# A recommendation tower in one core: a group turned and projected in one step, four u banks, and a last round in pieces

### What does this kernel compute?

```python
x = layer_norm(dense_t @ Wd.T, gd, bd)
y = layer_norm(einsum('bnd,ed->bne', sparse_t, Ws), gs, bs)      # u below
y = layer_norm(einsum('bne,pn->bep', y, Wsi), gsi, bsi)          # y below
T = concatenate([x[:, None, :], swapaxes(y, 1, 2)], axis=1)      # 33 rows of 128
Z = einsum('bnd,bmd->bnm', T, T)
out = layer_norm(Z[:, TRIL_I, TRIL_J] @ Wl.T, gl, bl)            # the layer; 384 columns are used
h = concatenate([out[:, :384], zeros, dense_t], axis=1)
h = maximum(h @ W_top1 + b_top1, 0.0)
h = maximum(h @ W_top2 + b_top2, 0.0)
return h @ W_top3
```

### What does the change do?

u gets two pairs of banks in place of one and y one pair in place of two. Projection moves from step s+1 into step s, mixing from s+2 to s+1, pairs from s+3 to s+2. The other stages of TensorE (turn of the pairs, layer, top layers) move between a step's turn and its projection and use their own bank. VectorE's transposes of z write the 8x8 squares that the layer reads directly; the copies that packed them are gone, and the weights' order follows. In the last round the layer's norm, its transposes and the top layers are done chunk by chunk on ScalarE and VectorE, and the stages of the round before it run inside the last steps.

```diff
-MIX = 2
-PAIR = MIX + 1
+MIX = 1
+PAIR = 2
-TURN_Z = PAIR + GROUPS, PAIR + GROUPS + 1
-TURN_PAIRS = {TURN_Z[1] + 1: (0, 1), TURN_Z[1] + 2: (2, 3), TURN_Z[1] + 3: (4,)}
-LAYER = {at + 1: chunks for at, chunks in TURN_PAIRS.items()}
-STATS = max(LAYER) + 1
+TURN_Z = {GROUPS + 1: Z_ORDER[:3], GROUPS + 2: Z_ORDER[3:]}
+TURN_PAIRS = {GROUPS + 2: (4,), GROUPS + 3: (0, 1, 2, 3)}
+LAYER = {GROUPS + 4: (4, 2), GROUPS + 5: (3, 0, 1)}
+STATS = GROUPS + 5
...
-        ps_u = ps("ps_u", [128, 2, GT, E])
-        ps_y = ps("ps_y", [128, 2, 2, 512])
+        ps_u = ps("ps_u", [128, 2, 2, GT, E])
+        ps_y = ps("ps_y", [128, 2, 512])
...
             def project(g):
                 pe.wait_ge(emb_copied, g + 1)
-                wait(pe, u_scaled, g)
...
             def mix_features(g):
                 pe.wait_ge(u_scaled, g + 1)
-                wait(pe, y_shifted, g - 1)
+                wait(pe, y_shifted, g)
...
+            def step(s):                       # TensorE
+                turn_gathers(s)
+                other_stages(s)
+                project(s)
+                if live(s - MIX):
+                    mix_features(s - MIX)
+                if live(s - PAIR):
+                    pairs(s - PAIR)
...
-            top1(LAST - 1, (0, 1, 2, 3))
-            turn_pairs(LAST, (0, 1, 2, 3), ps_y[:, 0, 0, :])
-            turn_pairs(LAST, (4,), ps_y[:, 0, 1, :])
-            for c in range(CHUNKS):
-                pe.wait_ge(zt_copied, len(TURN_PAIRS) * LAST + c // 4 + 1)
-                interaction_layer(LAST, (c,), ps_y[:, 1, 0, :])
-            top2(LAST - 1)
-            late_top1(DENSE_K)
-            turn_layer(LAST, ps_y[:, 0, 0, :])
+            s = STEPS - 1
+            turn_gathers(s)
+            mix_features(s - 1)
+            project(s)
+            pairs(s - 2)
+            other_stages(s)
+            mix_features(s)
+            pairs(s - 1)
+            other_stages(s + 1)
+            late_top1_dense((0, 1))
+            pairs(s)
+            other_stages(s + 2)
+            for n, chunks in enumerate(LATE_TURNS[:2]):
+                turn_pairs(LAST, chunks, late_turn_bank(n))
+            pe.wait_ge(zt_copied, len(TURN_PAIRS) * LAST + 1)
+            interaction_layer(LAST, LATE_TURNS[0], ps_y[:, 1, :])
             pe.wait_ge(h2_ready, LAST)
+            turn_pairs(LAST, LATE_TURNS[2], late_turn_bank(2))
...
             def step(s):                       # ScalarE
                 if live(s):
                     copy_gathers(s)
                 for r, chunks in due_of(s, TURN_PAIRS):
-                    copy_pairs(r, chunks[0] // 2, chunks, ps_u[:, 1, 2:4, :].rearrange("p a b -> p (a b)"))
...
-                if live(s - 1):
-                    square_u(s - 1)
-                    root_u(s - 1)
+                    copy_pairs(r, 0 if chunks == (4,) else 1, chunks, ps_p[:, :])
+                if live(s):
+                    square_u(s)
+                    root_u(s)
+                if due(s, RELU1) and live(s):
+                    relu1(round_at(s, RELU1))
+                if live(s - MIX):
+                    square_y(s - MIX)
                 if due(s, STATS):
                     root_l(round_at(s, STATS))
...
                 if live(s - MIX):
                     root_y(s - MIX)
...
             def turn_z(r, part):               # VectorE
...
+                    nc.vector.transpose(z_rows(part), z_raw[:, :, 1 + 8 * part:9 + 8 * part].rearrange(
+                        "p b j -> p j b")).then_inc(z_ready, 1)
...
             def step(s):                       # VectorE
+                if live(s - MIX):
+                    shift_y(s - MIX)
+                if live(s):
+                    invert_u(s)
+                    scale_u(s)
+                if live(s - MIX):
+                    sum_y(s - MIX)
                 if due(s, STATS):
                     stats_l(round_at(s, STATS), ps_p[:, :])
+                for r, parts in due_of(s, TURN_Z):
+                    for part in parts:
+                        turn_z(r, part)
                 if live(s - MIX):
+                    invert_y(s - MIX)
+                    scale_y(s - MIX)
```

More of the change, by code:

```diff
@@ L38 @@
 TOPK = (USED + DD) // 128
-MIX = 2
-PAIR = MIX + 1
+MIX = 1
+PAIR = 2
 STEPS = ROUNDS * GROUPS
-TURN_Z = PAIR + GROUPS, PAIR + GROUPS + 1
-TURN_PAIRS = {TURN_Z[1] + 1: (0, 1), TURN_Z[1] + 2: (2, 3), TURN_Z[1] + 3: (4,)}
-LAYER = {at + 1: chunks for at, chunks in TURN_PAIRS.items()}
-STATS = max(LAYER) + 1
+LAST = ROUNDS - 1
+SQUARES = [(jb, ib) for jb in range(P // 8) for ib in range(jb, P // 8)]
+Z_AT = [SQUARES.index((jb, jb)) - jb for jb in range(P // 8)]
+Z_ORDER = 3, 2, "sums", 1, 0
+Z_PARTS = len(Z_ORDER)
+Z_READY = 5, 5, 4, 4, 3
+TURN_Z = {GROUPS + 1: Z_ORDER[:3], GROUPS + 2: Z_ORDER[3:]}
+TURN_PAIRS = {GROUPS + 2: (4,), GROUPS + 3: (0, 1, 2, 3)}
+LATE_TURNS = (4,), (2, 3), (0, 1)
+LAYER = {GROUPS + 4: (4, 2), GROUPS + 5: (3, 0, 1)}
+FIRST, FINAL = LATE_TURNS[0][0], LATE_TURNS[-1][-1]
+STATS = GROUPS + 5
 TURN_L = STATS + 1
 TOP1 = {TURN_L + 1: (0, 1), TURN_L + 2: (2, 3)}
[L50 to L53, removed]
+RELU1 = TURN_L + 2
+TOP2 = RELU1 + 1
 def group_tiles(q):
@@ L200, in dlrm_tower @@
                              "l_turned", "lt_ready"))
-        late_h1_mm, late_h1_ready, late_h2_mm, late_h2_ready = (
-            sem(n) for n in ("late_h1_mm", "late_h1_ready", "late_h2_mm", "late_h2_ready"))
         h1_mm, h1_ready, h2_mm, h2_ready, out_mm, out_copied, stored = (
             sem(n) for n in ("h1_mm", "h1_ready", "h2_mm", "h2_ready", "out_mm", "out_copied", "stored"))
+        lt_part = [sem(f"lt_part{c}") for c in range(USED // 128)]
+        late_h1_mm, late_h2_mm = sem("late_h1_mm"), sem("late_h2_mm")
+        h1_part = [sem(f"h1_part{c}") for c in range(H1 // 128)]
+        h2_part = [sem(f"h2_part{c}") for c in range(H2 // 128)]
         def wait(eng, s, n):
@@ L240, in z_cols, with z_rows, z_of_sums, late_turn_bank @@
             return slice(at, at + P + 1)
-        def h1_bank(c):
[L244 to L252, removed]
+        def z_rows(jb):
+            whole = z[:, :]
+            return bass.AP(whole.tensor, whole.offset + 64 * Z_AT[jb], [list(whole.ap[0]), [8, 8], [64, P // 8], [1, 8]])
+        def z_of_sums():
+            whole = z[:, :]
+            at = 64 * SQUARES.index((2, 2)) + 32
+            return bass.AP(whole.tensor, whole.offset + at, [list(whole.ap[0]), [128, 2], [8, 4], [1, 4]])
+        def h1_bank(c):
+            return (ps_u[:, 1, 0, 0, :], ps_u[:, 1, 1, 0, :], ps_y[:, 0, 0:BT], ps_z[:, 0:BT])[c]
+        def late_turn_bank(n):
+            return (ps_u[:, 0, 0, :, :], ps_u[:, 0, 1, :, :], ps_p[:, :].rearrange("p (k e) -> p k e", e=E))[n].rearrange(
+                "p k e -> p (k e)")
+        def late_bank(c):
+            return (ps_u[:, 0, 0, 0, :], ps_u[:, 0, 1, 0, :], ps_p[:, 0:BT])[c]
         LAYER_K, DENSE_K = tuple(range(USED // 128)), tuple(range(USED // 128, TOPK))
@@ L419, in turn_layer, with late_turn_layer @@
                 mm.then_inc(l_turned, 1)
+            def late_turn_layer():
+                for c in range(USED // 128):
+                    pe.wait_ge(l_scaled, LAST + c + 1)
+                    nc.tensor.transpose(late_bank(c), l_norm[:, 128 * c:128 * (c + 1)], identity[:, :]).then_inc(l_turned, 1)
             def top1(r, chunks):
@@ L452, in late_top1 @@
                 for c in chunks:
[L453 to L459, removed]
+                    for k in DENSE_K:
+                        nc.tensor.matmul(h1_bank(c), w_top1[:, k, 128 * c:128 * (c + 1)],
+                                         dense[:, k - USED // 128, BT * LAST:BT * ROUNDS], start=(k == DENSE_K[0]), stop=False)
@@ L461, in late_top2, with late_top1 @@
+            def late_top1():
+                for k in LAYER_K:
+                    pe.wait_ge(lt_part[k], 1)
+                    for c in range(H1 // 128):
+                        mm = nc.tensor.matmul(h1_bank(c), w_top1[:, k, 128 * c:128 * (c + 1)], l_t[:, k, :], start=False,
+                                              stop=(k == LAYER_K[-1]))
+                        if k == LAYER_K[-1]:
+                            mm.then_inc(late_h1_mm, 1)
             def late_top2():
                 for k in range(H1 // 128):
-                    pe.wait_ge(late_h1_ready, k + 1)
+                    pe.wait_ge(h1_part[k], 1)
@@ L474, in output, with other_stages @@
                 mm.then_inc(out_mm, 1)
-            def step(s):
-                if live(s):
-                    turn_gathers(s)
+            def other_stages(s):
                 for r, chunks in due_of(s, TURN_PAIRS):
-                    pe.wait_ge(u_scaled, min(s - 1, STEPS))
-                    turn_pairs(r, chunks, ps_u[:, 1, 2:4, :].rearrange("p a b -> p (a b)"))
-                if live(s - 1):
[L483 to L487, removed]
+                    if chunks != (4,):
+                        pe.wait_ge(zt_copied, len(TURN_PAIRS) * r + 1)
+                    elif r > 0:
```

(139 more changed lines are left out.)

96 lines of the change are left out of this document (39 added, 57 removed).

### What did one profiled run look like?

One profiled execution on the slowest core, in us unless ns is written; L12 is line 12 of the kernel. 1 busy time (PEld: TensorE's weight loads), 2 busy tenths in 40 slices (PEclk: granted clock), 3 DMA queues, 4 the chain that ended last, 5 costly groups with the idle time before them and its releaser, 6 DMA issues.

```text
span 194.1 us, 5540 instructions
## 1 busy us (share of the span) xinstructions
PE 154.2 (79%) x2144; PEld 119.9 (62%) x2144; DVE 126.1 (65%) x294; ACT 100.6 (52%) x416; POOL 102.0 (53%) x108
## 2 busy tenths in 40 slices
PE   0265898998776788995999899866989991598994
PEld 0253787445556677554799767665978651494873
DVE  2632965598897885488877877877897688700300
ACT  3013455466776555367854766857557752303152
POOL 1777777777777777777777777878200000000000
PEclk9995555899996555799669999969999999579999
DMA  4533617411111111111011101111000000000000
GB/s 96 165 88 57 269 30 279 148 31 32 27 30 27 29 23 30 27 32 27 25 25 30 32 21 30 26 25 29 19 3 0 3 0 3 0 0 0 3 0 0
DMA packets 5302, 8.37 MB, mean 43 GB/s; under 512 B 2400, under 2 KB 3100, under 8 KB 5021
## 3 DMA queue, kind: packets, MB, share of 16 engines
q0 software_dynamic: 3328, 3.41, 8.0%
q1 hardware_dynamic: 1949, 4.61, 7.3%
HBM read 8.01 MB, written 0.00 MB: 41 GB/s over the span
## 4 chain that ended last, share of the span: by engine, by line
PE 44%; DVE 20%; issue 13%; ACT 11%; POOL 8%; DMA 3%; SPq 0%; DVEq 0%; ACTq 0%
POOL emb L295 8%; PE ps_y L383 7%; PE ps_p L429 6%; PE ps_u L371 6%; DVE y_var L814 5%; PE ps_z L397 5%; DVE rows L824 4%; PE ps_p L411 4%; ACT u_sq L578 3%; DVE y L807 3%; PE ps_p L440 3%; PE ps_u L360 3%; PE ps_y L411 2%; ACT y_sq L592 2%; DVE y_rstd L818 2%
## 5 line engine op out<-in xcount | busy, mean ns | idle before, releaser
L295 POOL DMA_INDIRECT emb<-tbl,idx x104 | 101.8, 979 | 35.1 <-issue 30.8
L383 PE MATMUL ps_y<-wsi,u_norm 64*128 64x96 f32 (+3 forms) x512 | 39.5, 304 | 0.0
L383 PEld LDWEIGHTS ps_y<-wsi,u_norm 64*128 64x128 f32 x512 | 38.8, 228 | 0.8 <-DVE u_norm L799 0.8
L807 DVE SCALAR_TENSOR_TENSOR y<-ps_y,vec,shift 128x512 f32<-128x512 f32 x32 | 23.9, 747 | 13.3 <-PE ps_y L383 13.1
L578 ACT ACTIVATE u_sq<-ps_u 128x128 f32<-128x128 f32 x104 | 27.8, 291 | 0.1
L572 ACT COPY emb_t<-ps_u 128x256 f32<-128x256 f32 (+1 forms) x32 | 10.7, 333 | 33.0 <-PE ps_u L371 23.2
L360 PE MATMUL ps_u<-identity,emb 128*128 128x128 f32 x52 | 13.8, 334 | 15.6 <-issue 12.0
L592 ACT ACTIVATE y_sq<-y 128x512 f32<-128x512 f32 x32 | 20.0, 624 | 11.6 <-DVE y L807 11.5
L397 PE MATMUL ps_z<-rows 128*32 128x33 f32 x1024 | 16.7, 213 | 11.0 <-DVE rows L824 11.0
L371 PE MATMUL ps_u<-ws_c,emb_t 64*128 64x128 f32 x208 | 24.3, 351 | 0.0
L814 DVE TENSOR_REDUCE y_var<-y_sq 128x16 f32<-128x512 f32 x32 | 21.7, 679 | 2.4 <-ACT y_sq L592 2.4
(11 more groups left out here) (105 smaller groups left out, 168.4 us busy)
## 6 DMA issues: line engine op xcount, KB each, us to landing
emb<-tbl,idx POOLq DMA_INDIRECT x104, 2.4
wl<-wl_chunks SPq DMA_DIRECT2D x1, 1280.0 KB
w_top<-w SPq DMA_DIRECT2D x1, 1280.0 KB, 6.2
dense<-dense_t SPq DMA_DIRECT2D x1, 512.0 KB, 4.4
w_top<-w SPq DMA_DIRECT2D x1, 512.0 KB, 3.6
pick<-picks SPq DMA_DIRECT2D x1, 255.0 KB, 2.6
wsi_raw<-wsi_rows SPq DMA_DIRECT2D x1, 208.0 KB, 2.5
wd<-wd_t SPq DMA_DIRECT2D x1, 128.0 KB, 2.5
```

Source lines behind the costliest of these rows:

```text
L295: pool.indirect_dma_start(emb[:, k, :], None, tbl, bass.IndirectOffsetOnAxis(ap=idx[:, g:g + 1], axis=0),).then_inc(gathered[q], 16)
L383: mm = nc.tensor.matmul(ps_y[:, g % 2, w, lo:hi], u_norm[rows_of, tile, :], wsi[rows_of, tt, b0:b1, :], start=(n == 0), stop=(n == len(par ...
L807: nc.vector.scalar_tensor_tensor(y[:, g % 2, :, :].rearrange("e (w b) p -> e w (b p)", w=2), y_bank(g), col("gs"), shift[:, :, :].rearrang ...
```

### How long did it take before?

| | |
|---|---|
| median of 3 runs | 195.98 us (195.95 to 198.95) |
| the profiled execution | 195.89 us, span 194.1 us, mean granted TensorE clock 0.851 |
| busy share of the span | TensorE 79%, VectorE 65%, ScalarE 52%, GpSimd 53% |
| TensorE busy from 95 to 115 us | 19.02 of 20 us |
| TensorE busy from 155 to 168.6 us | 6.99 of 13.6 us |
| first top layer of two rounds, one after the other | begins at 99.38 and at 135.80 us, 36.4 us apart |
| last pairs end, end of the span | 166.48 and 194.1 us |

### What was predicted before the run?

A ring from projection to projection through VectorE and ScalarE, plus other stages, was to set a round of 41 to 42 us: about 18 us lost in the loop, 12 won in the tail, net 6 slower, 201 us (188 to 212).

### Did it help?

The edit cost 16.9% of the run time.

The changed kernel takes 229.51 us, the kernel before 196.52 us beside it: 1.169 times as long (95% interval 1.161 to 1.177). The forecast was 201 us, 188 to 212. Some executions fall into a slower state; ratios here are of executions outside it, the times of a whole kernel medians of all.

What follows compares the result with a forecast made beforehand.

Steps and rivals of the forecast that it cites:

- The ring: Project, mix, shift y, scale u, sum and root y, copy, next project: about 4.75 us a step, 37 us a round.
- the round "at 41 to 42 us": Eight steps, with layer and top stages waiting in the ring: 41 to 42 us, 5.5 us more than before.
- the loop: The rounds of steps before the tail: about 18 us lost over some 3.25 rounds.
- The tail: Last pairs to end: 15 to 16 us instead of 27.6, about 12 won by moved top layers and norm in pieces.
- The way to the other side: Other stages fill TensorE's wait: round near 37 us, 3 us lost, tail's 12 remain, 187 us; faster had 0.25.

Runs made afterwards that it cites:

- the kernel with both rings open: Changed kernel with other stages behind the pairs, next group's turn also behind the pairs, its copy behind the square of y: 190.91 us, ratio 0.970; beside the whole-norm run 192.80 us.

### Why was the prediction right in direction and wrong in size?

The changed kernel took 229.5 us against a forecast of 201, 188 to 212. The main cause: the change ties each step of TensorE to the end of the same step's work on the other engines, twice. Once through ScalarE, because the copy that a projection needs stands behind the root of y of the step before; once through VectorE, because the pair turns, the turn of the layer's norm and the top layers stand ahead of the projection and wait for work at the end of a VectorE step. Undoing both in the order alone (turn and copy one step ahead, the other stages behind the pairs), with the banks, the direct squares and the tail of the change kept, took the kernel from 229.5 to 194.5 us, from 1.169 to 0.978 of the kernel before. Undoing only the first gave 239.2 us (1.203), only the second 218.2 us (1.093).

- **The ring was nearly right.** The forecast had one ring, from a projection through mixing, VectorE's norms and ScalarE's root and copy to the next projection, of about 4.75 us for a group of four tiles, 0.4 less for two, about 37 us a round. Measured where nothing else stood in it and TensorE ran at its full clock: 4.56 and 4.16 us.
- **The step that failed is the round "at 41 to 42 us".** The forecast gave TensorE's other stages 4 to 5 us on top of the ring's 37; the second round took 50.6 us, 13.6 above. Two terms are in that gap. The larger error is a term that was left out: the clock. With TensorE kept busy in its waits by matmuls that nothing reads, the round took 43.8 us at a granted clock of 1.00, against 50.6 at 0.76, and the whole kernel 218.1 us in place of 229.5; 6.8 us of this round hang on it. The other term was sized too small: what the stages add with their waits for VectorE and ScalarE, 43.8 less 37, about 7 us, and 8.5 above the ring as measured (five groups at 4.56 us and three at 4.16 make 35.3 us, an estimate). In the second round the longest of these waits were 4.6, 3.3, 2.3 and 1.7 us.
- **So the loop lost 43.2 us and not 18.** That is by how much later the last pairs end (209.68 against 166.48 us). With the waits filled they ended at 198.32 us, 31.8 later than before: over the whole loop the filling gave back 11.4 us, 0.4 up to the first top layer (100.05 against 100.41 us), 6.8 in the second round and 4.1 in the third. Ahead of that layer the changed kernel had a granted clock of 0.64 from 55.5 us on; how much of the loss there is the clock's is not shown.
- **The tail won 8.5 us and not 12.** From the last pairs to the end it took 19.1 us after 27.6, where 15 to 16 were expected. Of the two top layers of the third round that were to move into the loop, the first did; the second still begins at 209.67 us, as the last pairs end. The norm in pieces, which was to be part of the gain, is worth nothing measurable: whole 191.4 us (0.966), in pieces 192.8 us (0.974), with intervals that overlap, on the kernel with both rings open. The norm is ready either way before its turn begins, which waits for ScalarE's copy of the earlier rounds' output. (The forecast's own sum, 18 lost less 12 won on 196 us, makes 202 and not 201.)
- **The way to the other side failed as the forecast feared.** It had the other stages fill TensorE's wait in the ring, for a round near 37 us and 187 in all. They don't, because they wait themselves. Placed behind the pairs they no longer wait, and a round fell from 50.6 to 47.2 us; with the copy a step ahead as well it fell to 37.4 us in the best order (190.9 us in all).
- **A first explanation fell.** The turn of the layer's norm had the longest single waits, 13.9 us in three. With that turn taken one step later they vanished, the waits for the copy rose by 12.8 us, and the kernel took 231.4 us, no less.

What stays open: why opening only the ring through the copy made the kernel slower (1.203 after 1.169). The stages' waits grew (5.0 us after 4.6 for the turn of the layer's norm), and the next group's turn then lay between projection and mixing; a version of it with the turn elsewhere was run only with the stages moved as well, and there its place made no difference clear of the noise (190.9 us behind the pairs, 194.5 ahead of the mixing, with intervals that overlap).

### What carries over to other kernels?

When a pipeline is made one step shallower, write down each engine's order for one step and follow every wait to the instruction that ends it: if the first instruction of step s+1 on one engine stands behind the last of step s on another, the step's time is the sum round that ring, whatever the busy shares say. The longest wait in a trace may hide a second one of much of its length, so take two suspects away alone and together before blaming either. Put stages that wait for another engine's late work behind the step's own work in an in-order queue, and reckon with the lower clock in what follows a wait of TensorE, as it was here behind waits of 2.3 and 4.6 us.

### What did the runs show of the hardware?

TensorE's clock took part in the loss. Behind waits of 2.3 and 4.6 us the projection of four tiles took 1.23 us and a mixing 1.81 us, and 0.71 and 1.01 us in the same steps with the waits filled: the lower and the upper of its levels, 1.2 and 2.4 GHz. A wait alone did not decide it: behind one of 3.3 us a mixing took 1.81 us in the second round and 1.02 us in the third. Over the second round the mean granted clock was 0.76, and 1.00 with the filling. The Trainium skill, TensorE: Matmul & The Clock Gate, section "A second HAM failure mode: psum-queue depth-cycling", tells of a kernel whose short idle times between groups of matmuls make the clock swing between half and full, which costs throughput. The trace agrees, here with waits on VectorE in place of that kernel's PSUM queue, and useless work put into them made the whole kernel about 11 us faster (1.110 of the kernel before in place of 1.169).
